# Attention output summed over eight pairs in one PSUM bank and turned once per sequence

**Profiler page.** How to read it: one execution, slowest core, us unless ns; L and a number is a source line. 1 busy time by engine, 2 the same in 40 slices (tenths; PEclk the granted TensorE clock), 3 DMA queues, 4 the chain that set the end, 5 groups by cost and what they waited for, 6 DMA issues and landing times. The chain is left out here.

```text
span 2072.9 us, 44846 instructions
## 1 busy us (share of the span) xinstructions
PE 1894.8 (91%) x13339; PEld 1480.8 (71%) x13339; DVE 1743.4 (84%) x5153; ACT 1446.3 (70%) x3803; POOL 151.4 (7%) x132
## 2 busy tenths in 40 slices
PE   4989899999999999969997797999999999999599
PEld 3877777777777777748876475677777777777377
DVE  6877889999999999967774698989999998999587
ACT  3547377778777778745571686778777787787487
POOL 0012300000000000000030430000000000000043
PEclk9999999999999999989998799999999999999799
DMA  2002100000000000000021230000000000000032
GB/s 68 1 7 78 37 12 4 8 8 3 10 8 3 11 6 5 1 21 1 1 61 33 66 98 26 12 4 8 11 3 8 8 3 11 6 5 1 11 112 82
DMA packets 69109, 44.72 MB, mean 22 GB/s; under 512 B 9449, under 2 KB 61793, under 8 KB 68961
## 3 DMA queue, kind: packets, MB, share of 16 engines
q1 hardware_dynamic: 68960, 43.17, 7.3%
HBM read 32.58 MB, written 2.10 MB: 17 GB/s over the span
## 5 line engine op out<-in xcount | busy, mean ns | idle before, releaser
L452 ACT ACTIVATE a_prob<-a_prob,a_neg_max 128x512 f32<-128x512 f32 (+3 forms) x1024 | 571.6, 562 | 251.3 <-DVE a_neg_max L528 251.3
L528 DVE CUSTOM_DVE_ANT_0 a_prob<-bank,a_rel 128x512 f32<-128x512 f32 (+3 forms) x1024 | 430.5, 486 | 13.1 <-issue 12.2
L376 PE MATMUL bank<-ident,a_prob 128*128 128x128 f32 x2560 | 374.9, 277 | 18.9 <-DVE a_prob L557 8.0
L376 PEld LDWEIGHTS bank<-ident,a_prob 128*128 128x128 f32 x2560 | 290.7, 141 | 108.5 <-ACT a_pt L457 44.5
L557 DVE TENSOR_SCALAR a_prob<-a_prob,a_inv 128x512 f32<-128x512 f32 (+3 forms) x1024 | 314.8, 382 | 4.5
L393 PE MATMUL bank<-a_pt,a_v 128*64 128x512 f32 (+3 forms) x2048 | 303.9, 439 | 0.0
L393 PEld LDWEIGHTS bank<-a_pt,a_v 128*64 128x64 f32 x2048 | 135.9, 136 | 152.7 <-issue 119.1
L457 ACT COPY a_pt<-bank 128x512 f32<-128x512 f32 x384 | 218.3, 569 | 4.8 <-PE bank L376 4.8
L452 ACT ACTIVATION_READ_ACCUMULATOR a_prob<-a_prob,a_neg_max 128x1 f32 x1024 | 198.5, 194 | 0.0
L337 PE MATMUL bank<-a_k_pair,a_q_pair 64*128 64x128 f32 (+3 forms) x1024 | 181.2, 347 | 10.0 <-DVE a_k_pair L544 7.0
L535 DVE COPY a_pt<-bank 128x512 f32<-128x512 f32 x256 | 175.0, 684 | 6.2 <-PE bank L376 6.2
(11 more groups left out here) (287 smaller groups left out, 3706.3 us busy)
## 6 DMA issues: line engine op xcount, KB each, us to landing
t_w<-in_L_ffn_w SPq DMA_DIRECT2D x64, 256.0 KB, 3.9
early<-in_L_ffn_w SPq DMA_DIRECT2D x32, 256.0 KB, 2.9
a_xt_seq<-pair_hi SPq DMA_DIRECT2D x64, 64.0 KB, 1.8
a_xt_seq<-pair_lo SPq DMA_DIRECT2D x64, 64.0 KB, 1.9
x_tokens<-in_L_attn_x SPq DMA_DIRECT2D x4, 512.0 KB, 7.2
out<-x_tokens SPq DMA_DIRECT2D x8, 256.0 KB, 2.4
early<-in_L_attn_w_qkv SPq DMA_DIRECT2D x2, 512.0 KB, 4.5
a_wo<-in_L_attn_w_out SPq DMA_DIRECT2D x2, 512.0 KB, 4.5
```

What stands on the lines that cost most here:

```text
L376: ins = pe.transpose(turn_to[c][:, col:col + P], prob[:, ring, u, src:src + P], ident[:])
L452: nc.scalar.activation(tile, tile, ACT.Exp, bias=neg_max[:, ring, o:o + 1], scale=-1.0, accum_out=total[:, ring, o:o + 1]).then_inc(s_e, 1)
L528: nc.vector.tensor_tensor_reduce(out=prob[:, ring, u, at:at + size], in0=score_at(u, i), in1=rel[:, T - size:T], scale=-slope, scalar=-MAS ...
```

**Starting point.**

| | before |
|---|---|
| median of 3 (lowest to highest) | 2075.19 us (2074.32 to 2076.26) |
| profiled execution, its span | 2074.7 us, 2072.9 us |
| granted TensorE clock, mean | 0.97 |
| TensorE (PE) busy | 1894.8 us, 91% |
| VectorE (DVE) busy | 1743.4 us, 84% |
| ScalarE (ACT) busy | 1446.3 us, 70% |
| turning copies on VectorE, line 535 | x256, mean 684 ns |
| turning copies on ScalarE, line 457 | x384, mean 569 ns |
| reciprocal on VectorE, line 550, in one slot | x1, 203 ns |
| addition of the output to x on VectorE, line 566 | x128, median 689 ns |

**Computes.**

```python
sim = jnp.einsum('bhid,bhjd->bhij', q, k)        # q is scaled
sim = sim + rel[None, :, :] * slopes             # first attention only
sim = jnp.where(causal, mask_value, sim)
attn = jax.nn.softmax(sim, axis=-1)
out = jnp.einsum('bhij,bhjd->bhid', attn, v)
out = out.transpose(0, 2, 1, 3).reshape(b, n, HEADS * DIM_HEAD)
return out @ w_out + b_out                       # no bias in the second
```

**Change tried.** The output products of a sequence's eight pairs are accumulated in a bank of their own, `summed`, with the roles swapped: the weights `wo` are stationary, and the 512 tokens of `av_t` stream through in one product a pair. The sum is turned: once per sequence ScalarE copies it, TensorE transposes it in four pieces, and VectorE adds it to x. The two 256-wide score blocks of a pair share the bank `z`, which also takes the values; the second block waits for the first one's end. All blocks but the widest are issued in the order `SCORES`, which alternates between heads with unequal widths. The value sums go to `ys[1]`, and stand, like the output product, in the middle of the slot. The fifth turning copy goes from VectorE to ScalarE, the inverse and the scaling are done in two halves, and two more slots are unrolled at the front and two added at the end.

```diff
+SCORES = ((0, 0, 0), (1, 2, 0), (0, 0, 1), (0, 0, 2), (1, 2, 1), (0, 1, 0), (0, 1, 1), (1, 2, 2), (0, 1, 2), (1, 0, 0),
+          (0, 2, 0), (1, 0, 1), (1, 0, 2), (1, 1, 0), (0, 2, 1), (1, 1, 1), (0, 2, 2), (1, 1, 2))
+FIRST_IN_Z = SCORES.index((0, 1, 0))
-    xs, ys, zs = bank[0:2], bank[2:4], bank[4:6]
+    xs, ys, z, summed = bank[0:2], bank[2:4], bank[4], bank[5]
-        return {..., 1: zs[u][:, 0:256]}[i]
+        return {..., 1: z[:, 256 * u:256 * u + 256]}[i]
# TensorE: scores (before: for i in (0, 3, 2, 1), for each part, both heads)
+                    for part in range(3):
+                        for u in range(2):
+                            ins = product(u, 3, part)
+                            if part == 2:
+                                ins.then_inc(s_s, 1)
+                    if past(n - 1):
+                        pe.wait_ge(s_ta, 4 * n - 5)
+                    if past(n - 2):
+                        pe.wait_ge(s_ac, n - 2)
+                    for at, (u, i, part) in enumerate(SCORES):
+                        if at == FIRST_IN_Z:
+                            pe.wait_ge(s_vc, ...)
+                        if (u, i, part) == (1, 1, 0):
+                            pe.wait_ge(s_z, n + 1)
+                        ins = product(u, i, part)
+                        if (u, i, part) == (0, 1, 2):
+                            ins.then_inc(s_z, 1)
+                        if at >= len(SCORES) - 2:
+                            ins.then_inc(s_s, 1)
# TensorE: output
-                    for i in range(TT):
-                        ins = pe.matmul(ys[1][:, P * i:P * i + P], av_t[:, P * i:P * i + P], wo[:, p],
-                                        start=True, stop=True)
-                    ins.then_inc(s_o, 1)
+                    if p == 0 and past(n):
+                        pe.wait_ge(s_oc, seq(b, k))
+                    pe.matmul(summed[:], wo[:, p], av_t[:], start=p == 0, stop=p == PAIRS - 1).then_inc(s_o, 1)
+                def turn_out(b):
+                    pe.wait_ge(s_oc, b + 1)
+                    pe.wait_ge(s_td, ...)
+                    for t in range(TT):
+                        ins = pe.transpose(turn0[:, P * t:P * t + P], out_t[:, P * t:P * t + P], ident[:])
+                    ins.then_inc(s_back, 1)
# TensorE: slot
                         project(b, k + 1, 1)
+                    if "O" in work:
+                        output(b, k - 3)
+                    if "A" in work:
+                        sum_values(b, k - 2)
                     if "T" in work:
                         turn(b, k - 1, 3)
...
                         turn(b, k - 1, 4)
-                    if "O" in work:
-                        output(b, k - 3)
-                    if "A" in work:
-                        sum_values(b, k - 2)
+                    if k == PAIRS + 3:
+                        turn_out(b)
# ScalarE: av_copy stood first in the slot; now
                         exponential(b, k, 7)
+                    if "A" in work:
+                        av_copy(b, k - 2)
                     if "T" in work:
                         turn_copy(b, k - 1, 3)
                     if "V" in work:
                         v_copy(b, k)
+                    if "T" in work:
+                        turn_copy(b, k - 1, 4)
+                    if k == PAIRS + 2:
+                        out_copy(b)
# VectorE
-                    dve.wait_ge(s_s, 6 * n + (1, 2, 3, 3, 4, 4, 5, 6)[o])
+                    dve.wait_ge(s_s, 4 * n + (o + 1 if o < 2 else 4))
...
-                    if "T" in work:
-                        turn_copy(b, k - 1, 4)
-                    if "O" in work:
-                        add_output(b, k - 3)
+                    if "S" in work:
+                        scale(b, k, 0)
                     if "P" in work:
                         k_low(b, k + 1)
                     if "S" in work:
-                        invert(b, k)
-                        scale(b, k)
+                        scale(b, k, 1)
+                    if k == PAIRS + 3:
+                        add_out(b)
```

More of the change, by code:

```diff
@@ L176, in score_at @@
     def score_at(u, i):
-        return {3: xs[u][:, 0:512], 2: ys[u][:, 0:384], 0: ys[u][:, 384:512], 1: zs[u][:, 0:256]}[i]
+        return {3: xs[u][:, 0:512], 2: ys[u][:, 0:384], 0: ys[u][:, 384:512], 1: z[:, 256 * u:256 * u + 256]}[i]
     with ExitStack() as ctx:
@@ L197, in attend @@
         av_t = sb("av_t", [P, T])
+        out_t = sb("out_t", [P, T])
         s_xt = [sem(f"xt{j}_in") for j in range(TT)]
@@ L202, in attend @@
         s_v, s_vc = sem("v_ready"), sem("v_copied")
-        s_s, s_sh, s_e = sem("scores"), sem("shifted"), sem("exps")
+        s_s, s_z, s_sh, s_e = sem("scores"), sem("first_half_of_z"), sem("shifted"), sem("exps")
         s_inv, s_n = sem("inv_ready"), sem("normed")
         s_t, s_td, s_ta = sem("turned"), sem("turns_by_vector"), sem("turns_by_scalar")
-        s_a, s_ac, s_o, s_x = sem("av_ready"), sem("av_copied"), sem("out_ready"), sem("x_added")
+        s_a, s_ac = sem("av_ready"), sem("av_copied")
+        s_o, s_oc, s_back, s_x = sem("out_summed"), sem("out_copied"), sem("out_turned"), sem("x_added")
         s_stat, s_go = sem("stats"), sem("scores_seen")
@@ L232, in slots @@
             slot(0, 2, "STVPA")
+            slot(0, 3, "STVPAO")
+            slot(0, 4, "STVPAO")
             with loop(0, B - 1) as b:
-                for k in range(3, PAIRS + 3):
+                for k in range(5, PAIRS + 5):
                     slot(b, k, "STVPAO")
-            for k in range(3, PAIRS + 3):
+            for k in range(5, PAIRS + 5):
                 slot(B - 1, k, ("S" if k < 8 else "") + ("T" if k < 9 else "") + ("V" if k < 6 else "")
-                     + ("P" if k < 7 else "") + ("A" if k < 10 else "") + "O")
+                     + ("P" if k < 7 else "") + ("A" if k < 10 else "") + ("O" if k < 11 else ""))
         def seq(b, k):
@@ L283, in turn_rest @@
                         pe.wait_ge(s_xl, j - 1)
-                    if j >= 4:
-                        pe.wait_ge(s_td, j - 3)
+                    if j >= 4 and j % 2 == 0:
+                        pe.wait_ge(s_td, j // 2 - 1)
+                    if j >= 4 and j % 2 == 1:
+                        pe.wait_ge(s_ta, 4 * (j // 2 - 1))
                     for t in range(TT):
@@ L316, in values @@
                         hi, lo = xt_seq[:, 0, tile], xt_seq[:, 1, tile]
-                    pe.matmul(zs[1][:], hi, w_split[:, 2, 0, cols], start=True, stop=False)
-                    pe.matmul(zs[1][:], lo, w_split[:, 2, 0, cols], start=False, stop=False)
-                    pe.matmul(zs[1][:], hi, w_split[:, 2, 1, cols], start=False, stop=True).then_inc(s_v, 1)
+                    pe.matmul(z[:], hi, w_split[:, 2, 0, cols], start=True, stop=False)
+                    pe.matmul(z[:], lo, w_split[:, 2, 0, cols], start=False, stop=False)
@@ L321, in scores, with product @@
+                    pe.matmul(z[:], hi, w_split[:, 2, 1, cols], start=False, stop=True).then_inc(s_v, 1)
                 def scores(b, k):
                     n, ring = PAIRS * b + k, k % 2
+                    def product(u, i, part):
+                        rows, tile, keys = slice(DH * u, DH * u + DH), slice(P * i, P * i + P), slice(0, P * (i + 1))
+                        q_part, k_part = ((0, 0), (1, 0), (0, 1))[part]
+                        return pe.matmul(score_at(u, i), q_pair[rows, ring, q_part, tile],
+                                         k_pair[rows, ring, k_part, keys], start=part == 0, stop=part == 2)
@@ L323, in scores @@
                     pe.wait_ge(s_ql, n + 1)
                     pe.wait_ge(s_kl, n + 1)
-                    for i in (0, 3, 2, 1):
+                    for part in range(3):
                         for u in range(2):
[L328 to L347, removed]
-                                ins.then_inc(s_s, 1)
@@ new lines, in scores @@
+                            ins = product(u, 3, part)
+                            if part == 2:
+                                ins.then_inc(s_s, 1)
+                    if past(n - 1):
[4 more added lines that the diff above has]
+                        if at == FIRST_IN_Z:
+                            pe.wait_ge(s_vc, min(n + 2, N_PAIRS) if isinstance(n, int) else n + 2)
+                        if (u, i, part) == (1, 1, 0):
[5 more added lines that the diff above has]
+                            ins.then_inc(s_s, 1)
@@ L352, in turn @@
                     if c == 0:
-                        pe.wait_ge(s_n, n + 1)
-                    if c == 0 and past(n):
-                        pe.wait_ge(s_td, 2 * n - 1)
+                        pe.wait_ge(s_n, 2 * n + 2)
+                        if past(n):
+                            pe.wait_ge(s_td, n)
+                        if k == PAIRS + 3:
+                            pe.wait_ge(s_x, b + 1)
                     if c == 1 and past(n):
-                        pe.wait_ge(s_td, 2 * n)
```

(63 more changed lines are left out.)

**Outcome.** New time over old: 1.0018, so close to no change.

The changed kernel takes 2078.7 us, the one before 2074.4 us (medians of 20 executions each). The ratio of the means is 1.0018, with a 95% interval of 1.0011 to 1.0026. It became slightly slower, where 2055 us had been predicted.

The account below looks back on a forecast made before the run. TensorE was taken to bound both attentions, about 1250 of 2075 us. Gains of 13, 13 and 6 us less costs of 8 and 4 made 20 us less: 2055 us, between 2030 and 2082.

Parts of the forecast that it names:

- TensorE sets the pace: Inside both attentions: TensorE busy for all of a 9.77 us slot, VectorE 9.01 and ScalarE 7.93, neither limiting a plain slot.
- The new demand on ScalarE: ScalarE's copy of the values, now before the next scores, should be in time, with 1.8 us idle per slot.
- 13 us less waiting of TensorE for VectorE: In the attentions, two waits of 2.1 us each in 400 us were expected to go, 13 us over 1250.
- 13 us from one wide output product instead of four short ones: Output product on TensorE, 0.98 us in eight short records: one 512-column product should save some 0.10, 13 us.
- 6 us from scores of unequal width side by side: Scores on TensorE: shortest blocks beside the other head's longer ones hide up to 0.18 us; 0.05 counted after the bank wait.
- 8 us for turning the output: Four added transposes per sequence on TensorE, 16 times 0.5 us, a cost of 8 us.
- 4 us for a longer drain of the attentions: End of each attention: a longer drain costing perhaps 2 us, 4 in all.
- The forecast of the way to a slower time: Unequal widths no longer run together in the array's halves; scores grow 0.4 us a pair, giving 2112 us; slower: chance 0.18.

**Why the prediction was wrong.**

**The cause of the outcome.** TensorE has no free time in a plain slot of the attentions (one pair's work, away from the turn of the eight-slot loop), and the change made its slot longer, 9.99 us instead of 9.77, 128 times. Two things did it. First, the two heads' 256-wide score blocks share a bank, and the second waits for the first; the wait takes 0.14 us a slot. With nothing but the first head's block issued earlier, so that the wait has passed when it is reached, the slot took 9.85 us and the kernel 2063.4 instead of 2078.7. Second, the value sums, which divide TensorE's array in two, were moved from beside the scores, which divide it too, to the middle of the slot, between products on the whole array. That adds a fourth change between the whole and the divided array, worth 0.15 us in the steps of the trace. With the sums put back to the slot's end on top of a rearranged score order, the slot fell from 9.83 to 9.71 us and the kernel from 2061.3 to 2054.3. Against this stands a real gain of about 1.7 us per sequence where the loop turns, and together they nearly cancel.

Added up over 128 slots and sixteen sequences, roughly: 27 us gained at the turns of the loop, 5 from the output product, 4 from the third of the five parts in which a pair's blocks are turned, and 3 where the attentions end; 17.5 lost in the scores, 19.5 by the move of the value sums and 7 for turning the output. That is 5 us more; 4.3 were measured, where 20 less had been forecast.

**TensorE sets the pace: right.** It was busy 392.8 of 400 us before and 399.1 after, and VectorE and ScalarE had time to spare throughout. The new demand on ScalarE was also met: in one slot of the changed kernel its copy of the values ended at 502.35 us, and the first score product into that bank started at 503.17.

**13 us less waiting of TensorE for VectorE: right in kind, too small.** Only two waits, 4.2 us in 400, had been counted; TensorE's idle time fell by 6.2. The extra of eight slots over plain ones fell by 1.7 us, the new turning left aside, which would be 27 us over sixteen sequences. With two additions a slot put back on VectorE, eight slots went from 80.8 to 81.9 us, and the kernel to 2095.7. That accounts for 1.1 of the 1.7 us; the rest is not explained.

**13 us from one wide output product instead of four short ones: mis-sized.** It saved 0.04 us a pair instead of 0.10, 5 us instead of 13. The eight short records stepped by 0.111 us each, the two wide ones by 0.43: for the same columns 0.89 and 0.86 us. So the short ones lost almost nothing to their weight loads, and the other 0.10 us of the 0.99 from the output product to the value sums was the change of the array's division, which the change to the kernel keeps.

**6 us from scores of unequal width side by side: a step that failed.** The forecast took the wait between the two halves of the shared bank as a part of what interleaving would gain, and expected 0.05 us less a slot; it was 0.14 more, 17.5 us in all. The cost is not only the wait. In one slot of the changed kernel, by the single records of the trace, the first block's last product starts at 503.461 and lasts 0.278 us; the waiting product starts 0.06 us after its end, at 503.796, and the other head's next product, which has nothing to wait for, starts at 503.800, held up behind it. The products after these are late too: for the same width a step of 0.28 us follows, where 0.175 is usual. And the interleaving itself won nothing, since the scores take 2.12 us, as before, when the first block is issued early.

**The move of the value sums: put at nothing, the other step that failed.** The forecast has no term for it and gives no reason why it should cost nothing. The same products run in another place, at a loss of 19.5 us. The trace before already showed the price, at each of the three places where the array's division changes (from the output product to the value sums, from these to the scores, from the scores to the turning). Between 128-wide products on one division TensorE steps by 0.11 us; the step from the value sums to the scores is 0.20, and the first step of the turning after the scores is 0.165. So a change costs some 0.09 us on the step into it and some 0.06 on the step after it, 0.15 together. Steps between products on the whole array, waits included, lose nothing, but for 0.03 us at the third part of the turning. The Trainium skill says in "TensorEngine Tiling (Array Packing)", section Key Properties, that changing the tiling mode drains the engine. The traces here agree, at some 0.15 us a change.

**8 us for turning the output: right**, 0.43 us per sequence instead of 0.5, 7 us. **4 us for a longer drain of the attentions: wrong in sign.** In the first attention it is 21.6 us from the last scores to the last addition to x, instead of 23.1, and in the second, too, the last product of the output ends 1.4 us sooner after the last scores.

**The forecast of the way to a slower time** was that unequal widths would not overlap. They do; the kernel became slower for other reasons, and by less. And that the kernel with both causes mended takes 2054.3 us, where 2055 had been forecast for it as it was, is chance: it comes from another sum.

**What to carry to other kernels.**

On an engine without free time, add up the steps from start to start and ask of every move what its new neighbours are: products that divide the array belong together, since two kinds of division side by side cost one change where products on the whole array between them would make it two. A semaphore between two products of the same engine should be set where the first has long ended, because in the slot read above it held up the other half's products behind it as well. An engine that looks relieved may pay only at the loop's turn; look at the slots one by one before taking the gain for every one of them.

**What the runs showed that was not expected.**

The two halves of the array, one for each head of a pair, run ahead of each other. In the changed order a 384-wide product of the second head stands behind a 256-wide one of the first head, and its record starts at 503.245, the other's at 503.342, since each half goes on as soon as it is free itself; in all 40 slots from 400 to 800 us the later one in the program starts some 0.1 us ahead. This holds only while no product waits: at the semaphore both halves stop, and the waiting product and the other half's next one start within 0.004 us of each other.
